# Out-degree histogram of a graph kernel: column one-hots become ramps written by ScalarE, and second differences of their sum give the counts

**Profile.** The page is one execution under the profiler, slowest core; times in us unless marked ns, Lnnn a source line. Parts: engine busy times, 40 slices in busy tenths (PEclk is TensorE's granted clock), DMA queues, the critical chain, the costliest instruction groups (busy, mean ns, idle before and its releaser), DMA issues.

```text
span 1378.5 us, 37186 instructions
## 1 busy us (share of the span) xinstructions
PE 1174.5 (85%) x7085; PEld 874.6 (63%) x7207; DVE 1129.4 (82%) x4520; ACT 949.1 (69%) x2684; POOL 658.1 (48%) x627
## 2 busy tenths in 40 slices
PE   1175999999999677777787479999999999999996
PEld 1151778887778566666666456666666666666663
DVE  6899888888887699999999738787878787877786
ACT  4202677777777577787877637777777777777776
POOL 3082777777600677776777253333333333333310
PEclk9987999999999899999999869999999999999998
DMA  1012577777766688888888635555555555555543
GB/s 38 6 31 54 168 212 213 212 215 215 212 182 190 186 272 260 265 263 265 263 266 261 194 98 159 169 166 168 165 169 166 166 166 166 166 166 168 164 154 113
DMA packets 190951, 245.79 MB, mean 178 GB/s; under 512 B 44075, under 2 KB 96705, under 8 KB 190904
## 3 DMA queue, kind: packets, MB, share of 16 engines
q1 hardware_dynamic: 155576, 209.31, 49.2%
q0 software_dynamic: 18816, 25.76, 7.3%
q10 hardware_dynamic: 16512, 10.23, 2.3%
HBM read 170.22 MB, written 87.77 MB: 187 GB/s over the span
## 4 chain that ended last, share of the span: by engine, by line
PE 67%; DVE 19%; issue 6%; ACT 4%; DMA 2%; DVEq 0%; ACTq 0%; SPq 0%; another core or an unknown queue 0%; POOL 0%; POOLq 0%
PE pA L1457 9%; PE pD L1545 6%; PE pB L1517 6%; PE pB L1512 6%; PE pC L1553 6%; PE pC L1555 6%; PE pA L1471 5%; PE pC L1457 5%; PE pA L1478 3%; DVE fst L1178 3%; DVE early L1170 2%; DVE fhot L1161 2%; PE pA L1485 2%; PE pB L1493 2%; PE pB L1494 2%
## 5 line engine op out<-in xcount | busy, mean ns | idle before, releaser
L913 POOL DMA_INDIRECT early<-in_x_dram,sidx x196 | 224.0, 1143 | 125.0 <-issue 92.8
L1512 PEld LDWEIGHTS pB<-w,aT 128*128 128x128 f32 x1568 | 205.9, 192 | 23.3
L1512 PE MATMUL pB<-w,aT 128*128 128x128 f32 x1568 | 206.6, 275 | 3.8
L1307 ACT COPY aT<-pA 128x512 f32<-128x512 f32 x196 | 114.9, 586 | 88.6 <-PE pA L1457 84.4
L913 POOL DMA_INDIRECT ga<-hs_tab,sidx x100 | 115.6, 1156 | 123.7 <-DMA hs_tab<-go 78.9
L913 POOL DMA_INDIRECT ga<-x_tab,dense_src x50 | 49.9, 998 | 177.5 <-issue 155.4
L913 POOL DMA_INDIRECT late<-hs_tab,sidx x96 | 112.0, 1166 | 40.4 <-issue 40.4
L1238 DVE TENSOR_TENSOR aT<-pC,early 128x512 f32<-128x512 f32 x98 | 67.8, 692 | 74.9 <-PE pC L1457 74.9
L1379 ACT ACTIVATE mT<-pC,bn1c 128x512 f32<-128x512 f32 x98 | 67.4, 688 | 87.5 <-PE pC L1557 44.0
L1295 ACT ACTIVATE go<-early,fnm,frs 128x128 f32<-128x128 f32 x300 | 125.6, 484 | 1.9 <-DVE fnm L1154 1.9
L1295 ACT ACTIVATE late<-early,fnm,frs 128x128 f32<-128x128 f32 x288 | 120.7, 484 | 0.7 <-DVE fnm L1154 0.6
(11 more groups left out here) (289 smaller groups left out, 3000.7 us busy)
## 6 DMA issues: line engine op xcount, KB each, us to landing
early<-in_x_dram SPq DMA_DIRECT2D x97, 256.0 KB
early<-msg_tab SPq DMA_DIRECT2D x196, 96.0 KB, 1.9
hs_tab<-go SPq DMA_DIRECT2D x50, 256.0 KB
gx<-hs_tab SPq DMA_DIRECT2D x50, 256.0 KB
x_tab<-go SPq DMA_DIRECT2D x50, 256.0 KB, 3.1
gx<-x_tab SPq DMA_DIRECT2D x50, 256.0 KB
gx<-in_x_dram SPq DMA_DIRECT2D x49, 256.0 KB
out_dram<-go SPq DMA_DIRECT2D x49, 256.0 KB, 2.6
```

The lines of the kernel that those rows point to most:

```text
L913: nc.gpsimd.indirect_dma_start(out=dest, out_offset=None, in_=(x, hs_tab, x1_tab)[s][:, :], in_offset=bass.IndirectOffsetOnAxis(ap=index, ...
L1307: nc.scalar.copy(aT[g.b][:, :], pA[g.b][:, :]).then_inc(ph.evacuated, 1)
L1512: last = nc.tensor.matmul(pB[g.b][:, i * P:(i + 1) * P], aT[g.b][:, i * P:(i + 1) * P], (w1 if s == 0 else w2)[:, :], start=False, stop=i ...
```

**Starting point.**

| what | before |
|---|---|
| time, median of 3 runs (lowest, highest) | 1382.77 us (1380.09, 1384.97) |
| profiled execution: its own time, its span | 1380.44 us, 1378.5 us |
| mean granted TensorE clock | 0.97 |
| busy: PE, DVE, ACT, POOL | 85%, 82%, 69%, 48% |
| column one-hots (L1042), first and last start | 73.5 us, 125.6 us |
| ScalarE idle before L1270, released by DVE L1060 | 62.2 us |
| 74 to 100 us: busy PE, DVE, ACT; granted clock | 22.97, 25.96, 0.00 us; 0.80 |
| 100 to 126 us: the same | 18.94, 25.50, 1.13 us; 0.74 |
| 126 to 134 us: the same | 1.84, 5.94, 7.39 us; 0.68 |
| 200 to 300 us (stage 0): the same | 99.03, 85.14, 75.86 us; 1.00 |
| in-degree matmuls (L1414), two blocks of 98 | the first block busy 5.38 us |
| `places` (L1046, L1048), one block | 6.69 us and 0.57 us |
| L1379, ScalarE 128x512 with a bias pointer, mean of one | 688 ns |

**Task.**

```python
src = jnp.concatenate([_s, _d, _loop])     # 6250 + 6250 random edges, one self-loop per node
dst = jnp.concatenate([_d, _s, _loop])     # sorted by dst

def _graphconv(h, src_idx, dst_idx, W, b, n_nodes):
    ones = jnp.ones_like(src_idx, dtype=h.dtype)
    deg_out = jax.ops.segment_sum(ones, src_idx, num_segments=n_nodes)
    deg_in = jax.ops.segment_sum(ones, dst_idx, num_segments=n_nodes)
    norm_src = jax.lax.rsqrt(jnp.maximum(deg_out, 1.0))
    norm_dst = jax.lax.rsqrt(jnp.maximum(deg_in, 1.0))
    hs = h * norm_src[:, None]
    msgs = hs[src_idx]
    agg = jax.ops.segment_sum(msgs, dst_idx, num_segments=n_nodes)
    return agg * norm_dst[:, None] @ W + b

h = relu(_graphconv(x, src, dst, W1, b1, n))
h = relu(_graphconv(h, src, dst, W2, b2, n))
x = _layernorm(x + h)
# then an edge MLP, a segment sum over dst, a node MLP and a second layernorm
```

**Patch.** The 128x392 operand is no longer a one-hot of the edge's column c. It is a ramp, relu(j - c + 1) over the columns j, written by ScalarE with one activation per tile, its bias being 1 - c. The 128x128 row one-hot stays on VectorE. The matmul sums the ramps, and two differences along the columns turn the sum into counts. Operands are float16 in place of bfloat16. The in-degree blocks and the other VectorE work are set at other tiles, and one store counts on another semaphore.

```diff
+        hrow = ...; hcol = ...; ramp_at = sb("ramp_at", [P, G])
-        TURN, LAST = 18, 56
+        TURN, TURN2, LAST = 18, 40, 62
+        NORM, ROOTS = 84, 90
-            pair = early_flat[:, at:at + (P + G * B) // 2].bitcast(BF16)
+            pair = early_flat[:, at:at + (P + G * B) // 2].bitcast(F16)
...
+            step(nc.vector.tensor_scalar(ramp_at[:, :], hcol[:, :], -1.0, 1.0, ALU.mult, ALU.add))
...
             def hots(t, k):
                 wait(dve, f_hist, t - DEPTH + 1)
-                nc.vector.tensor_scalar(hist_hot[k], iota_b[:, 0:P], hrow[:, t:t + 1], None, ALU.is_equal)
-                nc.vector.tensor_scalar(hist_hotc[k], iota_c[:, :], hcol[:, t:t + 1], None, ALU.is_equal).then_inc(f_hot, 1)
+                nc.vector.tensor_scalar(hist_hot[k], iota_b[:, 0:P], hrow[:, t:t + 1], None, ALU.is_equal).then_inc(f_hot, 1)
...
+            for t in range(TURN):
+                hots(t, t % DEPTH)
             places(0)
-            for t in range(TURN):
+            for t in range(TURN, TURN2):
                 hots(t, t % DEPTH)
             dve.wait_ge(f_in, 1)
             places(1)
-            for t in range(TURN, LAST):
+            for t in range(TURN2, LAST):
...
             dve.wait_ge(f_hist, NC)
-            step(nc.vector.tensor_scalar(deg_out[:, :], pA[1][:, 0:G * B], 1.0, None, ALU.add))
+            nc.vector.tensor_copy(steps[:, 1:2], pA[1][:, 0:1])
+            step(nc.vector.tensor_copy(ramp_sum, pA[1][:, 0:G * B]))
+            step(nc.vector.tensor_tensor(steps[:, 2:G * B + 1], ramp_sum[:, 1:G * B], ramp_sum[:, 0:G * B - 1], ALU.subtract))
+            step(nc.vector.tensor_tensor(count_f, steps[:, 1:G * B + 1], steps[:, 0:G * B], ALU.subtract))
+            step(nc.vector.tensor_scalar(deg_out[:, :], count_f, 1.0, None, ALU.add))
             nc.vector.reciprocal(nsrc[:, :], deg_out[:, :]).then_inc(f_recip, 1)
-            step(nc.vector.tensor_copy(count_i, pA[1][:, 0:G * B]))
+            step(nc.vector.tensor_copy(count_i, count_f))
...
+            act.wait_ge(keys_set, 1)
+            def ramp(t, k):
+                wait(act, f_hist, t - DEPTH + 1)
+                nc.scalar.activation(hist_hotc[k], iota_c[:, :], ACT.Relu, bias=ramp_at[:, t:t + 1]).then_inc(f_ramp, 1)
+            for t in range(NORM):
+                ramp(t, t % DEPTH)
             act.wait_ge(f_recip, 1)
             nc.scalar.activation(ndst[:, :], ndst[:, :], ACT.Sqrt).then_inc(f_norm, 1)
+            for t in range(NORM, ROOTS):
+                ramp(t, t % DEPTH)
             act.wait_ge(f_degt, 1)
             act.wait_ge(f_deg16, 1)
             nc.scalar.activation(rootT, pB[0][:, :].rearrange("p (c q) -> p c q", c=4), ACT.Sqrt).then_inc(root_set, 1)
+            for t in range(ROOTS, NC):
+                ramp(t, t % DEPTH)
...
             def hist(t, k, start=False, stop=False):
                 pe.wait_ge(f_hot, t + 1)
+                pe.wait_ge(f_ramp, t + 1)
                 nc.tensor.matmul(pA[1][:, 0:G * B], hist_hot[k], hist_hotc[k], start=start, stop=stop).then_inc(f_hist, 1)
...
-                if t in (0, TURN):
-                    degrees_in(t // TURN)
+                if t in (TURN, TURN2):
+                    degrees_in(t // TURN2)
```

More of the change, by code:

```diff
@@ L259, in gnn @@
         dense_i = [flat(ga[1])[:, P + k * G:P + (k + 1) * G].bitcast(I32) for k in range(3)]
-        hrow = sb("hrow", [P, G]); hcol = sb("hcol", [P, G])
+        hrow = sb("hrow", [P, G]); hcol = sb("hcol", [P, G]); ramp_at = sb("ramp_at", [P, G])
         dense_src = sb("dense_src", [P, G], I32); dense_dst = sb("dense_dst", [P, G], I32)
@@ L292, in gnn @@
         count_i = flat(xT[0])[:, 0:G * B].bitcast(I32)
+        ramp_sum, steps, count_f = flat(aT[0])[:, 0:G * B], flat(aT[1])[:, 0:G * B + 1], flat(mT[0])[:, 0:G * B]
         low_i = flat(xT[1])[:, 0:G * B].bitcast(I32)
@@ L317, in gnn @@
         keys_set = own("keys_set"); keys_turned = own("keys_turned"); slots_set = own("slots_set")
-        f_hot = own("f_hot"); f_hist = own("f_hist"); f_hp = own("f_hp"); f_in = own("f_in"); f_recip = own("f_recip"); f_norm = own("f_norm")
+        f_hot = own("f_hot"); f_ramp = own("f_ramp"); f_hist = own("f_hist"); f_hp = own("f_hp"); f_in = own("f_in"); f_recip = own("f_recip"); f_norm = own("f_norm")
         f_degt = own("f_degt"); f_deg16 = own("f_deg16"); f_tabs = own("f_tabs"); f_fuse_pe = own("f_fuse_pe"); f_fuse = own("f_fuse"); f_parts = own("f_parts"); f_parts_in = own("f_parts_in")
         f_clean = own("f_clean"); padded = own("padded"); root_set = own("root_set"); root_parts = own("root_parts"); root_saved = own("root_saved")
-        bias_parts = own("bias_parts"); bias_saved = own("bias_saved"); bias_in = own("bias_in"); both_set = own("both_set"); rows_set = own("rows_set"); rows_saved = own("rows_saved"); counts_split = own("counts_split"); bias_step = own("bias_step"); pad_stored = own("pad_stored")
+        bias_parts = own("bias_parts"); bias_saved = own("bias_saved"); bias_in = own("bias_in"); both_set = own("both_set"); rows_set = own("rows_set"); rows_saved = own("rows_saved"); counts_split = own("counts_split"); bias_step = own("bias_step")
         class Phase:
@@ L760, in fast_sync @@
             sp.wait_ge(padded, 11)
-            sp.dma_start(msg_tab[NC * P:(NC + 1) * P, :], fd[0][:, 0:3 * D]).then_inc(pad_stored, 16)
+            sp.dma_start(msg_tab[NC * P:(NC + 1) * P, :], fd[0][:, 0:3 * D]).then_inc(f_tabs, 16)
             sp.wait_ge(bias_parts, 1)
@@ L793, in fast_sync @@
                         sp.dma_start(vedge[0:3, h, :], parts[1]).then_inc(f_parts_in, 16)
-                    sp.wait_ge(f_tabs, 16 * 4)
-                    sp.wait_ge(pad_stored, 16)
+                    sp.wait_ge(f_tabs, 16 * 5)
                 lag = 6
@@ L1001, in fast_vector @@
             step(nc.vector.tensor_scalar(dense_i[1], dense_src[:, :], 3, None, AND))
-            nc.vector.tensor_tensor(hcol[:, :], dense_i[2], dense_i[1], ALU.add)
+            step(nc.vector.tensor_tensor(hcol[:, :], dense_i[2], dense_i[1], ALU.add))
+            step(nc.vector.tensor_scalar(ramp_at[:, :], hcol[:, :], -1.0, 1.0, ALU.mult, ALU.add))
             dve.wait_ge(tiles_picked, 1)
@@ L1060, in fast_vector @@
             nc.vector.reciprocal(ndst[:, :], deg_in).then_inc(f_recip, 1)
+            nc.vector.memset(steps[:, 0:1], 0.0)
             for t in range(LAST, LAST + 6):
@@ L1064, in fast_vector @@
             nc.vector.tensor_copy(degT16[:, :, :], pB[0][:, :].rearrange("p (c q) -> p c q", c=4)).then_inc(f_deg16, 1)
-            for t in range(LAST + 6, LAST + 10):
+            for t in range(LAST + 6, NC):
                 hots(t, t % DEPTH)
@@ L1072, in fast_vector @@
             nc.vector.tensor_copy(rparts[2], rootT).then_inc(root_parts, 1)
-            for t in range(LAST + 10, NC):
-                hots(t, t % DEPTH)
             dve.wait_ge(f_hist, NC)
-            step(nc.vector.tensor_scalar(deg_out[:, :], pA[1][:, 0:G * B], 1.0, None, ALU.add))
+            nc.vector.tensor_copy(steps[:, 1:2], pA[1][:, 0:1])
[3 more added lines that the diff above has]
+            step(nc.vector.tensor_scalar(deg_out[:, :], count_f, 1.0, None, ALU.add))
             nc.vector.reciprocal(nsrc[:, :], deg_out[:, :]).then_inc(f_recip, 1)
-            step(nc.vector.tensor_copy(count_i, pA[1][:, 0:G * B]))
+            step(nc.vector.tensor_copy(count_i, count_f))
             step(nc.vector.tensor_scalar(low_i, count_i, 255, None, AND))
```

**Predicted.** VectorE bounds the histogram before, ScalarE's ramps after: last matmul near 116.1 us, 10.2 us earlier than 126.35 us. Less 1.3 us of tail that is 8.9 us, shaved to 8.3 us: 1374.5 us, range 1370.0 to 1380.0.

**After the run.** Run time went down by 0.85%.

| | before | after |
|---|---|---|
| time, median | 1382.51 us (4 runs, 1380.09 to 1384.97) | 1370.64 us (4 runs, 1369.54 to 1372.05) |
| ratio after to before, 95% interval | | 0.9915 (0.9894 to 0.9935) |
| profiled execution: its own time, its span | 1380.44 us, 1378.5 us | 1369.54 us, 1367.6 us |
| mean granted TensorE clock over the span | 0.97 | 0.97 |
| last histogram matmul starts | 126.0 us | 114.3 us |

The kernel is 11.9 us faster by the medians, which the interval puts between 9.0 and 14.7 us. Between the two profiled executions, from which the rows of the traces come, the difference is 10.9 us. The mean granted clock is the same, and through the histogram it is no higher than before (0.72 from 74 to 115 us, against 0.80 from 74 to 100 us and 0.74 from 100 to 126 us), so the clock does not explain the gain.

What follows compares the result with a forecast made beforehand.

Steps and rivals of the forecast that it cites:

- Its gain of 8.3 us: Whole kernel: histogram 10.2 us earlier less 1.3 us of longer tail, 8.9 us, shaved to 8.3 us for extra waits.
- That VectorE is the bound, a pair every 0.39 us: Histogram before the change: VectorE writes both operands of 98 matmuls, 0.39 us a pair, 38.6 us in all.
- That ScalarE would be the new bound: Histogram after the change: ScalarE writes 98 ramps from 60.3 us on, the last ending near 115.7 us.
- A ramp at 0.55 us: ScalarE's price per 392-column ramp, stretched from 128 columns at roughly 0.7 ns each; 98 ramps make 53.9 us.
- Two square roots among the ramps: On ScalarE during the histogram: two square roots of 0.53 and 0.6 us, added to the ramps.
- TensorE through by about 115 us at 0.33 us a matmul: Histogram matmuls, even at the lower level of 0.33 us each, plus 10.7 us of in-degree matmuls, finish by about 115 us.
- VectorE through with its half of the operands near 103 us: VectorE after the change: 15.5 us of one-hots, 14 us of other work and 7.3 us of first `places`.
- The tail from the histogram to stage 0 longer by 1.3 us: After the histogram: a PSUM copy and two subtractions add about 1.6 us; cheaper SBUF reads return 0.3 us.
- The 0.6 us that were taken off the gain for extra waits: Allowance on the whole kernel: the gain of 8.9 us was shaved to 8.3 us for extra waits.
- An earlier start of stage 0 is kept to the end: From stage 0 on: TensorE is 99% busy through stage 0, so an earlier start is kept, 8.9 us.
- The other side, a ramp at 0.688 us and a slower kernel: ScalarE's ramps: at 0.688 us each the histogram is 3.1 us later, time 1387.2 us; chance of slower 0.06.

**Why the prediction was right, and where it was off.**

The main cause of the measured 11.9 us: the histogram before stage 0 was bound by VectorE, which wrote both operands of 98 matmuls, and ends 11.6 us earlier (its last matmul ended at 126.35 us and ends at 114.80 us) because the wide operand is written by ScalarE, which had been idle, and because the in-degree blocks were moved so that ScalarE's 24 buffers do not fill. Two changed kernels show that both are needed. With the new order of work and the one-hots still on VectorE, the time was 1.0029 of that before (1.0018 to 1.0041). With ramps on ScalarE and the in-degree blocks at their old places it was 0.9989 (0.9978 to 1.0001): ScalarE stood 10.3 us with full buffers. Together they give 0.9915 (0.9894 to 0.9935). The way from the end of the histogram to stage 0 got 1.54 us longer, so stage 0 gives its first result 10.0 us earlier (134.9 against 144.9 us). The profiled executions differ by 10.9 us and the medians by 11.9 us; the histogram explains 10.0 of it, and the rest is within the interval of 9.0 to 14.7 us.

The prediction said 1374.5 us, range 1370.0 to 1380.0; measured 1370.64 us. It named the right limiting engine, before and after. Its gain of 8.3 us was too small, mainly because one term, the price of a ramp, was too large, and two terms that it left out hid more than half of that error. Step by step:

- That VectorE is the bound, a pair every 0.39 us: right. With the one-hots back on VectorE the last matmul starts at 124.8 us, against 126.0 us before and 114.3 us after.
- That ScalarE would be the new bound: right. With 25 more activations of the same size on it, 12.9 us of work, the histogram ended 12.0 us later and the whole was 13.3 us longer by the ratios.
- A ramp at 0.55 us: this term was too large. It measured 0.515 us (42 in 21.61 us), which over 98 ramps is 3.4 us earlier. The estimate stretched an activation with another pointer operand and float32 data from 128 to 392 columns at 0.7 ns a column, a figure that none of its rows gives (688 ns for 512 columns and 396 ns for 128, both measured before, make 0.76). A kernel whose ramps cover only 196 of the 392 columns gives the parts: 0.354 us for 196 columns and 0.515 us for 392 are 0.82 ns a column and 0.19 us fixed, against 0.26 us fixed and 0.7 ns a column in the estimate. The Trainium skill, page "ScalarE: Activation LUTs", section "What ACT_TABLE_LOAD costs", gives about 280 ns + 0.833 ns a column for an activation with a bias pointer, and an overlap of about 93 ns between neighbours. The estimate by that rule is that a ramp lasts 606 ns and comes every 513 ns, and that a half ramp lasts 443 ns. The trace agrees: 606 ns mean and 0.515 us a period, and 442 ns for the half ramp.
- Two square roots among the ramps: right in price, but a table load of 1.28 us ahead of the first was left out. It was there before too, at 42.40 us on an idle ScalarE; now it stands on the path. The stretch as measured is 60.73 us (start) + 98 x 0.515 us + 1.28 us (load) + 0.44 and 0.47 us (roots, start to next start) + 0.71 us (wait) = 114.1 us, and the last ramp ends at 114.2 us; predicted was 115.7 us. The prediction's own terms (60.3 + 53.9 + 0.53 + 0.6 us) add up to 115.3 us, 0.4 us less than it said; by luck, the first ramp came 0.4 us later than it said. Of the 3.4 us that the ramps gave, the load and the wait for full buffers took 2.0 us back.
- TensorE through by about 115 us at 0.33 us a matmul, so not the bound: right in effect, wrong in its figure. It had caught up by 105.1 us (16 matmuls in 3.09 us just before, 0.19 us each, at a granted clock of 1.00 from 100 to 108 us) and then waited 2.03 us for ScalarE. Its in-degree matmuls took 5.39 and 3.87 us, 9.3 us and not 10.7. The 0.33 us of the lower level that was assumed for all of them held only for some.
- VectorE through with its half of the operands near 103 us: it was 106.7 us, as it waited 5.4 us for TensorE in three places. Beside ScalarE's end this cost nothing.
- The tail from the histogram to stage 0 longer by 1.3 us: it is 1.54 us, so the term was too small by 0.24 us. The copies and differences added 1.87 us, not 1.6 us, of which the copy of one column out of PSUM, which was not counted, is 0.16 us; the 0.3 us that cheaper steps behind them were to return came back. The 0.6 us that were taken off the gain for extra waits are near the 0.71 us for which ScalarE did wait.
- An earlier start of stage 0 is kept to the end: right. Over the six kernels measured, whose stage 0 gave its first result between 131.1 and 148.6 us, the rest up to the last node matmul took 1219.2 to 1220.5 us. In the profiled pair 10.0 us at that point became 11.1 us at the last node matmul; 1.1 us is within what these six differ by. It arises between the last result of stage 0 and the first node matmul, which took 366.3 us before (449.8 to 816.1 us) and takes 365.0 us after (440.3 to 805.3 us); its cause is open.
- The other side, a ramp at 0.688 us and a slower kernel: that figure was the length of one activation of 512 columns out of PSUM, while what adds up over 98 ramps is the time from one start to the next, 0.515 us for a length of 0.606 us. The kernel with 25 more activations, 12.9 us or 0.13 us for each ramp, amounts to ramps at 0.65 us, and took 1.0011 of the time before (1.0002 to 1.0021).

**What to carry to other kernels.**

When an engine has to write two operands for every step and another stands idle, find a form of one operand that the idle engine can write in one instruction: a ramp needs only a bias, and two differences at the end undo it. Then ask what fills the buffers between the two: the move alone gave next to nothing here (0.9989 of the time before), because blocks in TensorE's order kept ScalarE waiting behind 24 full buffers. And what ran free on the idle engine can come onto the path with the work: here a table load did, and in two of the changed kernels the issue of stores did.

**What the runs showed of the hardware.**

- An activation's length is not its period, the time from one start to the next. The 392-column ramp lasts 606 ns but starts every 515 ns, and of 196 columns 442 ns and 354 ns: the neighbours overlap by about 90 ns in both.
- The table load ahead of the first square root lasts 1.28 us, and it begins with the end of the ramp before it: the 42 ramps end at 104.67 us, the load starts at 104.69 us, and the next ramp starts at 106.42 us. The Trainium skill, page "ScalarE: Activation LUTs", section "What ACT_TABLE_LOAD costs", gives about 1283 ns for the load and about 1380 ns of drain with it, for a switch to another set of functions. The first figure agrees; of the second nothing is seen here, where load and square root together held the ramps up for 1.75 us.
- The Trainium skill, page "ScalarE: Activation LUTs", section "Rules for kernel authors", says to use VectorE and not ScalarE for relu, as VectorE is up to about 3 times as fast per element in bf16, for operations with one source in its fastest mode. Here VectorE's 392-column one-hot (a comparison, written as bf16) took 0.23 us against 0.515 us for ScalarE's ramp, 2.2 times as fast, and the move to the slower engine won nonetheless, because that engine was idle. A ramp written by VectorE was not timed.
- Issuing six stores of 96 KB each holds ScalarE's own instructions up: the issues take 3.97 us from 127.47 us on, and the next activation starts at 131.48 us, in the kernel with the new order of work and the one-hots on VectorE. In the kernel with ramps over 196 columns they take 4.39 us. Behind the histogram, such a stretch costs time at the start of stage 0.
